# Three of four expert parts summed on TensorE in the closing stage, with three buffers of totals

## What was changed

TensorE takes part 1 too: three identity products a group, accumulated in one bank. VectorE makes two additions: x2 plus part 0, then plus the bank. `total` has three buffers, and `stats`, `mv`, `rstd` rotate through the three that already exist; `neg_mean` and `y_out` keep two. Waits on the semaphore `sum` count two a group.

```diff
-PART_BUFS = 4
+PART_BUFS, TOTALS = 4, 3
...
-        total = [take(GT, D) for _ in range(2)]
+        total = [take(GT, D) for _ in range(TOTALS)]
...
             for f in range(GROUPS):
                 if f >= PART_BUFS:
-                    sp.wait_ge(sem("sum"), 3 * (f - PART_BUFS + 1))
+                    sp.wait_ge(sem("sum"), 2 * (f - PART_BUFS + 1))
...
             for f in range(GROUPS):
-                inv_sqrt(f % 2, mv[f % 2][:, :, 1], "mv2", f + 1, "rstd2", f + 1)
+                inv_sqrt(f % TOTALS, mv[f % TOTALS][:, :, 1], "mv2", f + 1, "rstd2", f + 1)
...
-                    ins = act.activation(y_out[p][:, t, :], total[p][:, t, :], ACT.Identity,
-                                         scale=rstd[p][:, t:t + 1], bias=neg_mean[p][:, t:t + 1])
+                    ins = act.activation(y_out[p][:, t, :], total[f % TOTALS][:, t, :], ACT.Identity,
+                                         scale=rstd[f % TOTALS][:, t:t + 1], bias=neg_mean[p][:, t:t + 1])
...
             def sum_parts(f, p):
-                part, tot = parts[f % PART_BUFS], total[p]
+                part, tot = parts[f % PART_BUFS], total[f % TOTALS]
                 dve.wait_ge(sem(f"parts_loaded{f % PART_BUFS}"), 16 * (f // PART_BUFS + 1))
-                if f >= 2:
-                    dve.wait_ge(sem("normed"), f - 1)
+                if f >= TOTALS:
+                    dve.wait_ge(sem("normed"), f - TOTALS + 1)
...
                 v.tensor_tensor(tot, x2_f, part[:, :, 0, :], ALU.add).then_inc(sem("sum"), 1)
-                dve.wait_ge(sem("sum"), 3 * f + 1)
-                v.tensor_tensor(tot, tot, part[:, :, 1, :], ALU.add).then_inc(sem("sum"), 1)
-                dve.wait_ge(sem("pair_sum"), f + 1)
-                dve.wait_ge(sem("sum"), 3 * f + 2)
+                dve.wait_ge(sem("three_sum"), f + 1)
+                dve.wait_ge(sem("sum"), 2 * f + 1)
                 v.tensor_tensor(tot, tot, banks[f % 2][:, :].rearrange("p (t d) -> p t d", t=GT), ALU.add
                                 ).then_inc(sem("sum"), 1)
...
                 if f >= 2:
-                    pe.wait_ge(sem("sum"), 3 * (f - 1))
-                for k in (2, 3):
+                    pe.wait_ge(sem("sum"), 2 * (f - 1))
+                for k in (1, 2, 3):
                     ins = mm(banks[f % 2][:, :].rearrange("p (t d) -> p t d", t=GT), ident[:, :],
-                             parts[f % PART_BUFS][:, :, k, :], start=(k == 2), stop=(k == 3))
-                ins.then_inc(sem("pair_sum"), 1)
+                             parts[f % PART_BUFS][:, :, k, :], start=(k == 1), stop=(k == 3))
+                ins.then_inc(sem("three_sum"), 1)
```

More of the change, by code:

```diff
@@ L1258, in moments_of @@
             def moments_of(f, p):
-                dve.wait_ge(sem("sum"), 3 * f + 3)
+                dve.wait_ge(sem("sum"), 2 * f + 2)
                 for t in range(GT):
-                    v.bn_stats(stats[p][:, t, :], total[p][:, t, :]).then_inc(sem("stats2"), 1)
+                    v.bn_stats(stats[f % TOTALS][:, t, :], total[f % TOTALS][:, t, :]).then_inc(sem("stats2"), 1)
                 dve.wait_ge(sem("stats2"), GT * (f + 1))
@@ L1264, in moments_of @@
                 for t in range(GT):
-                    ins = v.bn_aggr(mv[p][:, t, :], stats[p][:, t, :])
+                    ins = v.bn_aggr(mv[f % TOTALS][:, t, :], stats[f % TOTALS][:, t, :])
                 ins.then_inc(sem("mv2"), 1)
@@ L1272, in neg_means @@
                     dve.wait_ge(sem("normed"), f - 1)
-                v.scalar_tensor_tensor(neg_mean[p][:, :], mv[p][:, :, 0], -1.0, rstd[p][:, :], ALU.mult, ALU.mult
+                v.scalar_tensor_tensor(neg_mean[p][:, :], mv[f % TOTALS][:, :, 0], -1.0, rstd[f % TOTALS][:, :], ALU.mult, ALU.mult
                                        ).then_inc(sem("neg_mean"), 1)
```

## The program it belongs to

```python
def _layernorm(x, axis=-1, eps=1e-05):
    m = jnp.mean(x, axis=axis, keepdims=True)
    v = jnp.var(x, axis=axis, keepdims=True)
    return (x - m) / jnp.sqrt(v + eps)
...
    fused = jnp.sum(w[..., None] * sel, axis=2)      # 4 weighted expert outputs per token
...
x = _layernorm(x + _L0_ffn_ref(x, ...), axis=-1)
```

## Baseline

| what | value |
|---|---|
| median of 3 runs | 629.36 us |
| the profiled execution: its time / its span | 626.13 us / 624.4 us |
| busy over the span: PE, DVE, ACT, POOL | 510.6, 410.6, 343.5, 385.6 us |
| closing stage: first addition to the end of the span | 583.75 to 624.4 us |
| granted TensorE clock, 584 to 588, 588 to 592, 592 to 596, 596 to 600, 600 to 612 us | 0.50, 0.80, 1.00, 0.57, 1.00 |
| DMA, 584 to 588, 592 to 596, 596 to 600, 600 to 604 us | 426, 256, 401, 277 GB/s |
| parts load of 1,024 KB, median from issue to landing (8 loads) | 7.1 us |
| output store of 256 KB, the same | 2.6 us |
| two identity products (4 matmul records), clock 1.00, at 604.45 us | 1.96 us |
| mean of an `ACTIVATE` of the stage (4 a group) | 482 ns |

### One profiled run, no edit

How to read it: one execution, slowest core, us unless ns; L and a number is a source line. 1 busy time by engine, 2 the same in 40 slices (tenths; PEclk the granted TensorE clock), 3 DMA queues, 4 the chain that set the end, 5 groups by cost and what they waited for, 6 DMA issues and landing times. The chain is left out here.

```text
span 624.4 us, 15245 instructions
## 1 busy us (share of the span) xinstructions
PE 510.6 (82%) x4603; PEld 439.9 (70%) x4603; DVE 410.6 (66%) x1120; ACT 343.5 (55%) x793; POOL 385.6 (62%) x414
## 2 busy tenths in 40 slices
PE   3999999999999999996630089999999999996651
PEld 3878888778787878775420079889999899995210
DVE  1754678695968778686548056666667666675484
ACT  0444556565655656554320077787778877784034
POOL 6142233877868686866777327777777777777132
PEclk9999999999999999998555599999999999999686
DMA  7020121232323230222228455575656857665882
GB/s 278 22 61 22 42 75 57 87 109 86 111 87 103 76 110 31 80 75 82 90 83 149 87 132 134 113 154 86 163 138 111 161 86 160 142 93 174 326 279 68
DMA packets 99799, 70.61 MB, mean 113 GB/s; under 512 B 71626, under 2 KB 84562, under 8 KB 98577
## 3 DMA queue, kind: packets, MB, share of 16 engines
q1 hardware_dynamic: 83266, 47.01, 29.8%
q0 software_dynamic: 8768, 17.07, 9.9%
q10 hardware_dynamic: 7696, 5.66, 3.4%
HBM read 28.49 MB, written 24.41 MB: 85 GB/s over the span
## 5 line engine op out<-in xcount | busy, mean ns | idle before, releaser
L650 POOL DMA_INDIRECT parts_dram<-arena x144 | 156.0, 1083 | 70.3 <-issue 39.3
L631 POOL DMA_INDIRECT rows_dram<-rows,pos x128 | 129.4, 1011 | 60.4 <-issue 35.4
L815 ACT ACTIVATE arena<-bank,b_s 128x256 f32<-128x256 f32 (+1 forms) x320 | 123.4, 445 | 39.4 <-PE bank L1295 30.5
L1293 PE MATMUL bank<-arena,w_all 128*128 128x256 f16 x256 | 70.6, 276 | 34.9 <-DMA arena<-rows_dram 33.3
L1544 PE MATMUL bank<-w_all,arena 128*128 x512 | 97.8, 219 | 0.9 <-DVE arena L1220 0.9
L1545 PE MATMUL bank<-w_all,arena 128*128 x512 | 97.2, 220 | 0.0
L1546 PE MATMUL bank<-w_all,arena 128*128 x512 | 97.0, 219 | 0.0
L1229 DVE TENSOR_TENSOR arena<-bank,arena 128x256 f32<-128x256 f32 x72 | 30.6, 425 | 66.3 <-PE bank L1546 64.8
L1294 PE MATMUL bank<-arena,w_all 128*128 128x256 f16 x256 | 70.5, 276 | 0.0
L1295 PE MATMUL bank<-arena,w_all 128*128 128x256 f16 x256 | 70.4, 275 | 0.0
L1212 DVE TENSOR_TENSOR arena<-arena 128x512 f16<-128x512 f32 x72 | 49.3, 685 | 19.2 <-ACT arena L823 19.1
(11 more groups left out here) (240 smaller groups left out, 1331.0 us busy)
## 6 DMA issues: line engine op xcount, KB each, us to landing
rows<-w_all SPq DMA_DIRECT2D x16, 512.0 KB
arena<-parts_dram SPq DMA_DIRECT2D x8, 1024.0 KB, 7.1
w_stage<-in_w1T_dram SPq DMA_DIRECT2D x16, 256.0 KB, 3.9
w_stage<-in_w2T_dram SPq DMA_DIRECT2D x16, 256.0 KB, 2.9
parts_dram<-arena POOLq DMA_INDIRECT x144
arena<-in_xT_dram SPq DMA_DIRECT2D x4, 512.0 KB, 6.3
xT_g<-in_xT_dram SPq DMA_DIRECT2D x8, 256.0 KB, 3.6
arena<-in_x_dram SPq DMA_DIRECT2D x8, 256.0 KB, 2.9
```

What stands on the lines that cost most here:

```text
L631: pool.indirect_dma_start(rows_dram, bass.IndirectOffsetOnAxis(ap=pos[p][:, n:n + 1], axis=0), rows[p][:, t, k, :], None).then_inc(sem(f"r ...
L650: pool.indirect_dma_start(parts_dram, bass.IndirectOffsetOnAxis(ap=dst, axis=0), y_s[j % Y_RING][:, h, :], None, bounds_check=limit, oob_i ...
L815: ins = act.activation(hid[p][:, f, n * width:(n + 1) * width], banks[2 + 2 * p + f // 2][:, at:at + width], ACT.Gelu, bias=b1_s[:, bass.d ...
L1293: mm(ps, lhi, rlo, start=start, stop=False)
```

## On the chip

Run time went down by 0.77%.

The changed kernel takes 621.89 us (median of 17 runs, 618.66 to 623.43). The kernel before, run beside it, takes 626.27 us (17 runs, 622.3 to 632.14). The ratio is 0.9923, 95% interval 0.9898 to 0.9947: 0.8% faster, some 4.8 us (the two medians are 4.4 us apart). The 629.36 us that stood before the prediction was the median of three runs, and lay 3.1 us above the later median.

What follows compares the result with a forecast made beforehand. VectorE was taken to pace the closing stage, with GpSimd close behind. Gain 7.5 us, less 1.8 for group 0 and 1.0 for late loads, about 4.7 us: 624.6 us predicted, range 620 to 629.

Steps and rivals of the forecast that it cites:

- 0.43 us of waiting: Closing stage, each period: VectorE waits 0.43 us for ScalarE to give back a buffer of totals; the third buffer removes it.
- group 0: Start of the closing stage: at the half clock a third product makes group 0's sum end some 1.8 us later.
- 0.69 for the addition: Closing stage, each period: VectorE's addition of part 1 takes 0.69 us; the third product on TensorE removes it.
- a period of about 3.0 us: Closing stage: aggregation to aggregation falls from 4.06 to about 3.0 us, 7.5 us shorter over seven periods.
- GpSimd's time: Closing stage: GpSimd's 1/sqrt ends 1.74 us after the aggregation starts, close to setting the new period.
- The four late loads: Closing stage: loads must come every 3.0 us, so these may cost up to 2 us; 1.0 us in the sum.
- The way to the other side: TensorE stays at half clock, 5.5 us a group, time 639 us; slower by over 1% had a chance of 0.10.

Runs made afterwards that it cites:

- 3.00 us: Period of the changed kernel without GpSimd's eps addition in the last layer norm, the power reading the variance directly; ratio to the kernel before 0.9900.

## Looking back

### Why the prediction was right

The prediction was 624.6 us, from a base of 629.36, and a gain of 4.7. The gain of the closing stage is 4.75 us in the traces and about 4.8 by the ratio, 0.8%, where a change of under 1% had been given a chance of 0.64. The measured 621.89 us lies in the range of 620 to 629; it is below the centre because the kernel before is faster in 17 runs (626.27) than in the first three.

**Main cause, shown.** The prediction had VectorE set the pace of the closing stage, with 0.43 us of waiting in it. The trace shows the loop that this wait belongs to: with two buffers of totals, VectorE's negative mean starts ScalarE, ScalarE's normalising frees the buffer for VectorE's first addition, and three additions later comes the next negative mean. In the kernel before:

```profile
604.22 0.16 DVE L1273 SCALAR_TENSOR_TENSOR neg_mean<-mv,rstd 128x4 f32<-128x4 f32 x1
...
604.41 1.65 ACT L839 ACTIVATE arena<-arena,neg_mean,rstd 128x128 f32<-128x128 f32 x4 [2.42 <-DVE neg_mean L1273]
```

The first addition follows at 606.16 and the next negative mean at 608.29 us: 4.07 us for a turn. The change takes one addition, 0.73 us from start to start, out of it. With three products and still two buffers of totals, and output buffers enough that no store stalled it, a group takes 3.34 us, which is 4.07 - 0.73, the stage 36.5 instead of 40.65 us, and the ratio is 0.9927; the full change has 0.9923. TensorE's longer products were hidden but for group 0. What stays open: the third buffer of totals alone had a ratio of 0.9934, which can't be told apart from these two, though its profile shows only 2.2 us of gain in the stage.

**The two parts do not add.** The prediction took 0.43 us of waiting for the third buffer of totals and 0.69 for the addition, a period of about 3.0 us. It is 3.28. Each part shortens a different chain, and the longer one sets the period: with the third buffer alone the loop through ScalarE is cut and the aggregation, GpSimd, negative mean chain gives 3.72 us; with the product alone the loop still rules, with 3.34 us; with both, GpSimd's chain gives 3.28. With the third buffer of totals alone the eight aggregations span 2.1 us less than before, with the third product and three output buffers 5.15 less (28.58 - 23.43), with both parts 5.55. Without the wait for ScalarE, VectorE waits for GpSimd instead, 0.44 us a group.

**The step that failed: GpSimd's time.** It was put at 1.74 us from the aggregation to the end of 1/sqrt, read from a period in which VectorE stood idle while GpSimd began. With the wait gone, VectorE's addition of two SBUF tensors is running when variance plus eps begins, and that operation takes 0.55 us instead of 0.20. The end comes after 599.17 + 1.01 - 598.08 = 2.10 us. Shown by exchanging the additions, so that the first one reads PSUM: 0.20 us again, 1.74 us to the end of 1/sqrt as forecast, a period of 2.92 us and eight aggregations in 20.53 us, 8.05 less than before. As the change stands, seven periods gave 5.55 us where 7.5 were forecast.

The trace of the kernel before had held this price. Its first period is the one without a wait for ScalarE, as both buffers of totals are still free, and takes 3.77 us, with both of GpSimd's operations stretched:

```profile
589.33 0.38 DVE L1265 BATCH_NORM_AGGREGATE mv<-stats 128x2 f32<-128x6 f32 x4
589.62 0.66 DVE L1250 TENSOR_TENSOR arena<-conv_hi,arena 128x512 f32<-128x512 f32 x1
589.79 0.55 POOL L600 TENSOR_TENSOR var_e<-mv,eps 128x4 f32<-128x4 f32 x1 [12.05 <-DVE mv L1265]
590.31 0.69 DVE L1252 TENSOR_TENSOR arena<-arena 128x512 f32<-128x512 f32 x1
590.42 1.49 POOL L602 TENSOR_TENSOR rstd<-var_e,minus_half 128x4 f32<-128x4 f32 x1
...
593.10 0.38 DVE L1265 BATCH_NORM_AGGREGATE mv<-stats 128x2 f32<-128x6 f32 x4
```

**Two prices that were too high, and luck.** Group 0 was to lose 1.8 us to a third product at the half clock. The first aggregation came only 0.80 us later after the first addition (6.38 instead of 5.58 us): TensorE's clock rose some 3.5 us after its first product (granted 0.66 over 584 to 586 us, 1.00 from 586) and not some 5.8 us after, as in the kernel before. With the third product and two buffers of totals it rose some 5.5 us after and the same stretch took 7.29 us, 1.71 more than before, close to the forecast; with three output buffers besides it took 6.60. So 0.80 is what this execution happened to lose. The four late loads were to cost 1.0 us and cost nothing: the last one reached TensorE 1.20 us late, and TensorE had that in hand. The sum 7.5 - 1.8 - 1.0 = 4.7 came out as 5.55 - 0.80 - 0 = 4.75: errors of 1.95 us one way and 2.0 the other cancelled.

**What the forecast did not name: the stores.** Faster groups leave less time for an output to land. With two output buffers ScalarE's group f waits for the store of group f-2, which it issued 1.68 us after beginning that group. A store so has 2 x 4.07 - 1.68 = some 6.5 us before the change and 2 x 3.28 - 1.68 = some 4.9 us after it, an estimate from the periods; the latest stores took 6.2 and 5.9 us. With the third product and two buffers of totals, a store of 256 KB once took 8.5 us, VectorE stood still for 4.01 us behind ScalarE, and the ratio was 0.9976. With the third buffer of totals alone a store took 9.3 us and ScalarE waited 5.74, but VectorE only 0.41. In the full change a store made ScalarE wait 2.68 us and VectorE not at all. That the third buffer of totals is worth this slack more than its 0.43 us a group is the reading that fits all traces, and a third output buffer in its place brought 0.9927. Shorter periods alone don't make the stores late: with 2.92 and 3.00 us the latest took 4.4 and 4.8 us. Each changed kernel was profiled once here, so how often a store is that late stays open.

**The way to the other side** was TensorE at half its clock, three products in 5.5 us a group and a time of 639 us. It did happen for single groups (5.46 us for the last three products after 3.60 us of idle, with the third product and two buffers of totals), but never for a row of them: in the full change TensorE was without a pause from 581.82 to 599.50 us, at the full clock after the rise.

### What to carry to other kernels

When a wait is taken away, ask what the other engines did during it: their times were measured while the waiting engine stood still. Look for a period of the old trace in which the wait is absent, such as the first one. Before adding the shares of two parts of a change, follow the second longest chain through one period (here aggregation, GpSimd, negative mean), with its operations priced as they run beside what will run then. And a shorter period leaves less time for each store: compare it with the latest landing in the profile, not the median. Check the terms of a forecast against the trace, and not only its sum.

### What the runs showed of the hardware

- GpSimd's small operations (128x4, inputs in SBUF) are held when they begin while VectorE adds two SBUF tensors: 0.55 instead of 0.20 us, 1.45 or 1.36 instead of 1.01. They end as if they had begun 0.15 us before the addition's end (598.54 + 0.55 against 599.04 us in the full change, 599.17 + 1.45 against 599.76 with the third buffer alone, where the power alone takes 1.01). Beside an addition with one input in PSUM they take 0.20 and 1.01 us. By the Trainium skill, page "SBUF — State Buffer", section "Who interferes with whom", a VectorE instruction with two SBUF inputs contends with a GpSimd instruction that reads SBUF; the trace agrees.
- The other way round there was no hold. With VectorE's two additions exchanged, its addition of SBUF tensors, begun 0.25 us after GpSimd's power and inside its 1.01 us, took 0.69 us and began 0.68 to 0.69 us after the addition before it, in seven groups of seven. By the Trainium skill, page "SBUF — State Buffer", section "SBUF: two separate sides", whichever of the two starts first has the shared pair for the whole instruction, and the other fully blocks. The run with the exchanged additions doesn't show that for this pair, and the measurement decides.
- Stores of 256 KB, issued before the last 1,024 KB load had landed, took 3.3 to 5.9 us to land in the profile of the full change, up to 8.5 with the third product alone and up to 9.3 with the third buffer alone. Issued after it, every store of these three profiles took 2.3 us.
